# A top-1 expert feed-forward kernel: the second product with its weights standing, and four token sizes for both products

## The chip, the cores and the metric

The kernel runs on one core of one Trainium2 chip. The metric is device time in microseconds, the median of several runs. The profiled execution is one run of the same program with the hardware profiler's records.

## The reference

2048 tokens of 256 numbers (8 x 256 x 256, fp32). For each token:

1. The condition: the token is scaled by a spectral gate, and as four quaternion parts multiplied from the right by a normalized quaternion and from the left by another one taken from its batch row. For the kernel this is one 256 x 256 rotation per token, the same for all.
2. Routing: logits = rotated token x router_w + router_b, softmax, argmax over 8 experts. One expert per token.
3. The expert: h = token x w1[e] + b1[e] (2048 columns), split into a and g (1024 each), u = a * sigmoid(g), y = u x w2[e] + b2[e] (256 columns).
4. out = x + y.

The number of tokens per expert is only known once the logits are there.

## The kernel before

**Stages.** Up to about 38 us the kernel loads x, builds the rotation, computes logits, ranks the tokens by expert, writes the rotated tokens to a buffer in memory (x_rows) and builds index lists (g_idx, s_idx) and control words (ctrl) that hold each expert's size class. Then a loop of eight tiles runs, one expert per tile. Up to three spare tiles would follow for experts with more than 512 tokens; here there are none.

**Precision.** Both products run on pairs of reduced-precision halves: every operand is split in a high part (written by ScalarE as fp32r) and a low part (the rest, by VectorE), and a product is three matmuls: hi x hi, hi x lo, lo x hi.

**One tile.** GpSimd gathers four blocks of 128 rotated tokens into xg by indirect DMA (`gather`, L414), and four blocks of x into y_out (`fetch`, L426). TensorE transposes the blocks that the size class needs (`turn`, L1052), ScalarE and VectorE split the result (xr_hi, xr_lo). The first product (`first_product`, L1082) runs over eight chunks c of 128 hidden columns, for g and a, with w1 standing and the tokens streaming, n columns wide: 96 matmuls per tile, with n from SIZES = (256, 288, 320, 352, 384, 512). ScalarE makes sigmoid(g + b1), VectorE multiplies with (a + b1), and both split the result into u_hi and u_lo, at widths of whole blocks (256, 384 or 512). There are three pairs of PSUM banks for the chunks; the third pair also takes the transposed tokens of the next tile, so `turn_held` (L1062), which stands between the two products of a tile, waits until VectorE has read chunk 5.

The second product (`second_product`, L1127; `row_blocks`, L1110) has u standing, 128 tokens at a time, and w2 streaming, 256 columns: 24 matmuls per block of 128 tokens, 2 or 3 blocks per tile here (21 blocks in all). Its result has tokens on the partitions. VectorE adds b2 (a copy of it on all partitions, b2_all) to the fetched x in y_out during chunk 6 (`add_b2`, L830), and adds the product in two bank-sized adds in chunk 2 of the next tile (`add_rows`, L844). Scatter to the output is by GpSimd's indirect DMA (`scatter`, L444). After the last tile `add_last` (L853) adds in pieces, so that block 1 is scattered while TensorE still works on block 0.

**Order.** GpSimd's order per tile i is: gather(i+1) once tile i is transposed, scatter(i-1) once y_done says so, fetch(i+1). SP loads w1 and w2 of the next tile when the raw weights have been split. ScalarE and VectorE split w1 of the next tile (four parts each) between two tiles, w2 in chunks 2 and 4. TensorE's instructions of a tile are selected by branches on the control word: `by_size` (L1139) is a binary search over the size classes, and its body is unrolled for each of them. Sizes 288 and 320 are one test deeper than 256, 352, 384 and 512. `landing` (L941) and `visit` (L935) are jumps into later code and back that the stream makes during setup.

Of the kernel before, what the change touches and what calls it, by code (L numbers as in the profile page):

```python
# [5 lines left out]
def adaln_moe_ffn_kernel(nc, x, cond, q_right, gate, router_w, router_b, w1, b1, w2, b2, out):  # L6
# [43 lines left out]
    LANDINGS = (0, 1, 2, 3, 5)  # L50
    CONSTS = 9
    BANK = (0, 1, 1, 0)
    PLACE = (0, 0, 1, 1)
# [10 lines left out]
    with ctx:  # L64
# [3 lines left out]
        def ps(name):  # L68
            return ctx.enter_context(nc.psum_tensor(name, [P, 512], F32))
# [26 lines left out]
        b1_t = sb("b1_t", P)  # L96
        b2_all = sb("b2_all", NE * DIM)
# [19 lines left out]
        def early(rows, cols):  # L117
            taken[0] += cols
            return b2_all[0:rows, taken[0] - cols:taken[0]]

        q_rows = sb("q_rows", QD, rows=13)
        b1_rows = early(P, P)
        sgn_l = early(P, 64)
# [54 lines left out]
        y_ps = [ps(f"y{h}_ps") for h in range(2)]  # L178
# [3 lines left out]
        early_ps, late_ps = y_ps  # L182
# [52 lines left out]
        b2_added = sem("b2_added")  # L235
# [9 lines left out]
        mm2_done = sem("mm2_done")  # L245
        outer_done = sem("outer_done")
        last_added = sem("last_added")
        y_done = [sem(f"y_done{h}") for h in range(2)]
# [51 lines left out]
        def _(sp):  # L300
# [4 lines left out]
            sp.dma_start(b1_rows[:, :], b1.rearrange("e (c f) -> (e c) f", f=P)).then_inc(b1_loaded, 16)  # L305

# [26 lines left out]
            for s in range(NSUB):  # L333
                sp.wait_ge(gathered[s], 16)
            sp.dma_start(b2_all[:, :], b2.rearrange("e d -> (e d)").partition_broadcast(P)).then_inc(b2_loaded, 16)
# [10 lines left out]
        def _(pool):  # L346
# [35 lines left out]

            row_bound = pool.to_reg(TOK - 1)
# [91 lines left out]
            def end_blocks(blocks):  # L475

                pool.wait_ge(last_added, 1)
                for s in range(1, min(blocks, 3)):
                    scatter_block(NE - 1, s)
                pool.wait_ge(last_added, 2)  # L480
                scatter_block(NE - 1, 0)
                if blocks == NSUB:
                    pool.wait_ge(last_added, 3)
                    scatter_block(NE - 1, 3)
# [18 lines left out]
        def _(act):  # L503
# [25 lines left out]
            def w2_hi_part(i):  # L529
# [3 lines left out]
                if i > 0:  # L533
                    act.wait_ge(mm2_done, i)
# [14 lines left out]
            nc.scalar.activation(b1_t[:, :], early_ps[:, 0:P], ACT.Copy).then_inc(b1_t_done, 1)  # L549
            for u in range(W1U):  # L550
                w1_hi_part(0, u)

            act.sem_inc(sig_done[NC - 2], 1)
# [27 lines left out]

            def gate_tile(i, e, n):
# [12 lines left out]
                hi_u(i, NC - 1, n)  # L595

# [4 lines left out]
            for e in range(NE):  # L601
                if_blocks(act, this_word(act, word_at), lambda blocks: gate_tile(e, e, blocks * P))
# [9 lines left out]
        def _(dve):  # L612
# [217 lines left out]
            def add_b2(i, e, blocks):  # L830

                if i == 0:
                    dve.wait_ge(b2_loaded, 16)
                dve.wait_ge(x_fetched[i % YB], (i // YB + 1) * NSUB * 16)
                rows = y_out[i % YB][:, 0:blocks * DIM].rearrange("p (s d) -> p s d", s=blocks)
                V.tensor_tensor(rows, rows, b2_all[:, bass.ds(e * DIM, DIM)].unsqueeze(1).to_broadcast([P, blocks, DIM]),
                                ALU.add).then_inc(b2_added, 1)

            def bank_rows(i, h):

                rows = y_out[i % YB][:, :].rearrange("p (s d) -> p s d", s=NSUB)
                return rows[:, 1:3] if h else rows[:, 0:4:3]

            def add_rows(i):  # L844

                dve.wait_ge(mm2_done, i + 1)
                dve.wait_ge(b2_added, i + 1)
                for h in range(2):
                    half = bank_rows(i, h)
                    V.tensor_tensor(half, y_ps[h][:, :].rearrange("p (s d) -> p s d", s=2), half, ALU.add)\  # L850
                        .then_inc(y_done[h], 1)

            def add_last(i, blocks):  # L853

                dve.wait_ge(b2_added, i + 1)
                dve.wait_ge(outer_done, i + 1)
                rows = bank_rows(i, 1)[:, 0:min(blocks - 1, 2)]
                V.tensor_tensor(rows, y_ps[1][:, :].rearrange("p (s d) -> p s d", s=2)[:, 0:min(blocks - 1, 2)], rows,
                                ALU.add).then_inc(last_added, 1)
                dve.wait_ge(mm2_done, i + 1)  # L860
                for a in range(2 if blocks == NSUB else 1):
                    rows = bank_rows(i, 0)[:, a]
                    V.tensor_tensor(rows, y_ps[0][:, a * DIM:(a + 1) * DIM], rows, ALU.add).then_inc(last_added, 1)
# [335 lines left out]
```

## Time and profile before

| what | us |
|---|---|
| median of 3 runs | 216.54 (216.03 to 217.68) |
| the profiled execution | 216.54 |
| its span, first to last instruction | 214.8 |
| TensorE matmul busy | 202.7 (94%) |
| VectorE busy | 158.1 (74%) |
| GpSimd busy | 128.5 (60%) |
| ScalarE busy | 122.3 (57%) |

Times are from the start of the span. PE is TensorE's matmul, PEld its weight load, DVE VectorE, ACT ScalarE, POOL GpSimd. A row in order of time gives start, duration, engine, source line, operation, output<-inputs, shape, count, and in brackets the idle time before it with what ended it. Matmuls are pipelined: their durations overlap, so the price of one is the distance between starts. A full fp32 matmul (L1002) leaves two records, an fp32r one leaves one. The names g_ps and a_ps are the PSUM pairs, y_ps the second product's banks, w_hi and w_lo the split weights.

### The profile page before, as it was taken

What the parts mean: (1) busy time and instruction counts of PE and PEld (TensorE: products, weight loads), DVE (VectorE), ACT (ScalarE), POOL (GpSimd) and SP (SyncE); (2) the same over time, 40 slices, a digit from 0 to 9 for tenths busy, and PEclk for the clock granted to TensorE, in tenths of its full rate; (3) what the DMA queues carried; (4) which work ended last, traced back from release to release, by engine and by line L of the source; (5) the groups of instructions that cost most, each with busy time, mean ns of one, the idle gap of its engine ahead of it and who ended that gap; (6) DMA issues with size and microseconds to landing.
All of it is one profiled execution on the core that took longest, in us unless ns stands there. A gap on an engine that the chain in (4) does not pass through costs nothing.

```text
span 214.8 us, 4367 instructions
## 1 busy us (share of the span) xinstructions
PE 202.7 (94%) x1512; PEld 190.2 (89%) x1513; DVE 158.1 (74%) x308; ACT 122.3 (57%) x206; POOL 128.5 (60%) x163
## 2 busy tenths in 40 slices
PE   7897759999999999999999999999999999999992
PEld 3677624999999999999999999899999999999991
DVE  4818934789846998398889879994898469874960
ACT  2454860485917574477684868473949185745620
POOL 6003467875700878368778878887487818720751
PEclk9999966999999999999999999999999999999998
DMA  5993844879956173957498559827845691820011
GB/s 150 374 360 134 289 143 118 261 232 305 282 162 261 49 256 73 326 163 249 84 320 281 172 148 350 273 75 215 322 130 166 188 314 60 254 44 0 25 40 37
DMA packets 17540, 41.26 MB, mean 192 GB/s; under 512 B 2920, under 2 KB 11241, under 8 KB 15338
## 3 DMA queue, kind: packets, MB, share of 16 engines
q1 hardware_dynamic: 12784, 30.48, 39.8%
q0 software_dynamic: 4512, 10.50, 19.1%
q8 instruction: 7, 0.11, 0.2%
q14 instruction: 19, 0.16, 0.2%
q10 hardware_dynamic: 218, 0.01, 0.1%
HBM read 36.78 MB, written 6.03 MB: 199 GB/s over the span
## 4 chain that ended last, share of the span: by engine, by line
PE 70%; DVE 11%; issue 6%; POOL 6%; DMA 3%; ACT 2%; DVEq 0%; ACTq 0%
PE y_ps L1121 8%; PE y_ps L1122 8%; PE y_ps L1123 8%; PE g_ps L1101 6%; PE g_ps L1106 6%; PE g_ps L1102 6%; PE a_ps L1106 6%; PE a_ps L1102 6%; PE a_ps L1101 6%; DMA xg<-x_rows,g_idx 3%; PE y_ps L931 3%; PE y_ps L926 2%; POOL y_out L429 2%; POOL out_dram L438 2%; DVE arena L821 2%
## 5 line engine op out<-in xcount | busy, mean ns | idle before, releaser
L438 POOL DMA_INDIRECT out_dram<-y_out,s_idx x30 | 43.9, 1465 | 42.5 <-DVE y_out L850 31.7
L573 ACT ACTIVATE arena<-g_ps,b_t 128x384 f32<-128x384 f32 (+1 forms) x64 | 34.4, 538 | 46.9 <-PE g_ps L1106 46.9
L821 DVE SCALAR_TENSOR_TENSOR arena<-a_ps,b_t,arena 128x384 f32<-128x384 f32 (+1 forms) x64 | 36.1, 564 | 29.9 <-PE a_ps L1106 26.9
L1121 PE MATMUL y_ps<-w_hi,u_hi 128*128 128x256 f32 x168 | 48.6, 289 | 0.1
L1122 PE MATMUL y_ps<-w_lo,u_hi 128*128 128x256 f32 x168 | 47.5, 283 | 0.0
L1123 PE MATMUL y_ps<-w_hi,u_lo 128*128 128x256 f32 x168 | 47.5, 282 | 0.0
L429 POOL DMA_INDIRECT y_out<-in_x_dram,g_idx x32 | 41.2, 1287 | 9.8 <-issue 9.5
L417 POOL DMA_INDIRECT xg<-x_rows,g_idx x32 | 35.9, 1122 | 14.5 <-issue 9.1
L712 DVE TENSOR_TENSOR w_lo<-w_raw,w_hi 128x1024 fp32r<-128x1024 f32 x32 | 37.3, 1221 | 5.0 <-DMA xg<-x_rows,g_idx 3.8
L579 ACT ACTIVATE u_hi<-arena 128x384 fp32r<-128x384 f32 (+1 forms) x64 | 30.7, 479 | 15.4 <-DVE arena L821 15.4
L1101 PE MATMUL g_ps<-xr_hi,w_hi 128*128 128x256 f32 (+3 forms) x128 | 36.9, 301 | 0.1
L1102 PE MATMUL g_ps<-xr_hi,w_lo 128*128 128x256 f32 (+3 forms) x128 | 36.6, 299 | 0.0
L1101 PE MATMUL a_ps<-xr_hi,w_hi 128*128 128x256 f32 (+3 forms) x128 | 36.6, 299 | 0.0
L1102 PE MATMUL a_ps<-xr_hi,w_lo 128*128 128x256 f32 (+3 forms) x128 | 36.6, 299 | 0.0
L1121 PEld LDWEIGHTS y_ps<-w_hi,u_hi 128*128 128x128 f32 x168 | 32.1, 191 | 0.8 <-DVE u_lo L827 0.5
L827 DVE TENSOR_TENSOR u_lo<-arena,u_hi 128x384 fp32r<-128x384 f32 (+1 forms) x64 | 32.0, 499 | 1.1 <-ACT u_hi L579 0.2
L1122 PEld LDWEIGHTS y_ps<-w_lo,u_hi 128*128 128x128 f32 x168 | 32.2, 192 | 0.0
L1123 PEld LDWEIGHTS y_ps<-w_hi,u_lo 128*128 128x128 f32 x168 | 32.2, 192 | 0.0
L526 ACT ACTIVATE w_hi<-w_raw 128x1024 fp32r<-128x1024 f32 x32 | 31.2, 1058 | 0.0
L1106 PE MATMUL g_ps<-xr_lo,w_hi 128*128 128x256 f32 (+3 forms) x128 | 28.1, 300 | 0.0
L1106 PE MATMUL a_ps<-xr_lo,w_hi 128*128 128x256 f32 (+3 forms) x128 | 27.9, 299 | 0.0
L1101 PEld LDWEIGHTS g_ps<-xr_hi,w_hi 128*128 128x128 f32 x128 | 24.2, 189 | 0.9 <-issue 0.7
(167 smaller groups left out, 296.2 us busy)
## 6 DMA issues: line engine op xcount, KB each, us to landing
w_raw<-in_L_ffn_w_dram SPq DMA_DIRECT2D x16, 1024.0 KB, 5.8
w_raw<-in_L_ffn_w_dram SPq DMA_DIRECT2D x16, 512.0 KB, 4.7
arena<-in_x_dram SPq DMA_DIRECT2D x4, 512.0 KB, 6.4
x_rows<-arena SPq DMA_DIRECT2D x8, 256.0 KB, 3.0
b_all<-in_L_ffn_b_dram SPq DMA_DIRECT2D x1, 1024.0 KB, 4.7
xg<-x_rows,g_idx POOLq DMA_INDIRECT x32, 6.7
y_out<-in_x_dram,g_idx POOLq DMA_INDIRECT x32, 4.4
out_dram<-y_out,s_idx POOLq DMA_INDIRECT x30, 3.7
```

The costliest lines, as they stand in the source:

```text
L417: nc.gpsimd.indirect_dma_start(out=xg[:, s * DIM:(s + 1) * DIM], out_offset=None, in_=x_rows, in_offset=bass.IndirectOffsetOnAxis(ap=g_idx ...
L429: nc.gpsimd.indirect_dma_start(out=y_out[i % YB][:, s * DIM:(s + 1) * DIM], out_offset=None, in_=x_flat, in_offset=bass.IndirectOffsetOnAx ...
L438: nc.gpsimd.indirect_dma_start(out=out_flat, out_offset=bass.IndirectOffsetOnAxis(ap=s_idx[:, i * NSUB + s:i * NSUB + s + 1], axis=0), in_ ...
L573: nc.scalar.activation(sig[:, c % SIG_RING, 0:n], pair[c % RING][1][:, 0:n], ACT.Sigmoid, bias=b1_t[:, bass.ds(e * (2 * NC) + (NC + c), 1) ...
L712: V.tensor_tensor(unit_of(w1_lo, u), raw_unit(u), unit_of(w1_hi[:, :].bitcast(F32), u), ALU.subtract)\
L821: V.scalar_tensor_tensor(u32[:, c % (8 - SIG_RING), 0:n], pair[c % RING][0][:, 0:n], b1_t[:, bass.ds(e * (2 * NC) + c, 1)], sig[:, c % SIG ...
L1101: T.matmul(dst, w_part(w1_hi, k), xh, start=(k == 0), stop=False)
L1102: T.matmul(dst, w_part(w1_lo, k), xh, start=False, stop=False)
L1106: last = T.matmul(dst, w_part(w1_hi, k), xr_lo[:, k * ITEM:k * ITEM + n], start=False, stop=(k == KH - 1))
L1121: T.matmul(dst, u_hi[:, uv], w2_hi[:, wv], start=first, stop=False)
L1122: T.matmul(dst, u_hi[:, uv], w2_lo[:, wv], start=False, stop=False)
L1123: last = T.matmul(dst, u_lo[:, uv], w2_hi[:, wv], start=False, stop=final)
```

## The change

The second product is turned round: w2 stands and the tokens stream, at the same n as the first product. For each half h of the 256 output columns there are 24 matmuls, 48 per tile. Its result has output columns on the partitions, so ScalarE adds b2 as a per-partition bias while it copies the result to SBUF (`biased`, into yt), and TensorE transposes it back into PSUM (`turn_back`). This takes place before chunk 2 of the next tile's first product, for three blocks whatever the size; after the last tile for four. The add to x becomes one instruction, and scatter waits for that one. SIZES becomes (224, 272, 336, 512) for both products, and ScalarE's and VectorE's widths are the largest size with that number of blocks: 224, 336 or 512. The second product is unrolled by size too, so TensorE goes through `by_size` twice per tile. b2 is loaded as 16 rows of 128 and turned together with b1; the 1 MB broadcast of b2 and `add_b2` go. Fetch and gather stay as they were.

```diff
-    SIZES = (256, 288, 320, 352, 384, 512)
+    SIZES = (224, 272, 336, 512)
     BLOCKS = [(size + P - 1) // P for size in SIZES]
+    WIDTH = {blocks: max(size for size, b in zip(SIZES, BLOCKS) if b == blocks) for blocks in BLOCKS}
+    TURNED = 3
...
+            sp.dma_start(b2_rows[:, :], b2.rearrange("e (h f) -> (e h) f", f=P)).then_inc(b2_loaded, 16)
...
-            sp.dma_start(b2_all[:, :], b2.rearrange("e d -> (e d)").partition_broadcast(P)).then_inc(b2_loaded, 16)
...
+            nc.gpsimd.memset(yt[:, :], 0.0).then_inc(yt_set, 1)
...
             def scatter(i):
-                for s in (0, 3, 1, 2):
-                    if PLACE[s] == 0:
-                        pool.wait_ge(y_done[BANK[s]], i + 2)
+                pool.wait_ge(y_done, i + 2)
+                for s in range(NSUB):
                     scatter_block(i, s)
...
+            FIRST = WIDTH[NSUB - 1]
+            def biased(i, e, h, first, cols, done=None):
+                act.wait_ge(half_done[h], i + 1)
+                put = nc.scalar.activation(yt[:, h * ITEM + first:h * ITEM + cols], y_half[h][:, first:cols], ACT.Identity,
+                                           bias=b2_t[:, bass.ds(e * KH + h, 1)])
+                if done is not None:
+                    put.then_inc(done, 1)
...
                     for u in range(W1U):
                         w1_hi_part(i, u)
+                        if u % 2 == 1:
+                            biased(i - 1, i - 1, u // 2, 0, FIRST, yt_done[u // 2])
...
+            def add_rows(i):
                 dve.wait_ge(x_fetched[i % YB], (i // YB + 1) * NSUB * 16)
+                dve.wait_ge(y_turned, i + 1)
+                rows, y = rows_of(i, 0, NSUB)
+                V.tensor_tensor(rows, y, rows, ALU.add).then_inc(y_done, 1)
             def add_last(i, blocks):
+                dve.wait_ge(x_fetched[i % YB], (i // YB + 1) * NSUB * 16)
+                dve.wait_ge(y_turned, i + 1)
+                for s in range(blocks):
+                    rows, y = rows_of(i, s, 1)
+                    V.tensor_tensor(rows[:, 0], y[:, 0], rows[:, 0], ALU.add).then_inc(last_added, 1)
...
+            def turn_back(subs):
+                for h in range(KH):
+                    for s in subs:
+                        last = T.transpose(y_half[h][:, s * P:(s + 1) * P], yt[:, h * ITEM + s * P:h * ITEM + (s + 1) * P],
+                                           ident[:, :])
+                return last
+            def turn_back_rows(at1, blocks):
+                for h in range(KH):
+                    pe.wait_ge(yt_done[h], at1)
+                turn_back(range(blocks)).then_inc(y_turned, 1)
...
+            def first_product(size, i, at1):
                 n = SIZES[size]
                 for c in range(NC):
+                    if c == 2:
+                        with pe.If(((i - 1) & 15) < NE - 1):
+                            turn_back_rows(at1, TURNED)
...
+            def second_product(size, at1):
+                n = SIZES[size]
                 pe.wait_ge(w2_split, at1)
+                pe.wait_ge(y_done, at1)
+                for h in range(KH):
+                    dst = y_half[h][:, 0:n]
+                    for c in range(NC):
+                        if h == 0:
+                            pe.wait_ge(u_lo_done[c], at1)
+                        wv = slice(c * DIM + h * P, c * DIM + (h + 1) * P)
+                        uv = slice(c * ITEM, c * ITEM + n)
+                        T.matmul(dst, w2_hi[:, wv], u_hi[:, uv], start=(c == 0), stop=False)
+                        T.matmul(dst, w2_lo[:, wv], u_hi[:, uv], start=False, stop=False)
+                        last = T.matmul(dst, w2_hi[:, wv], u_lo[:, uv], start=False, stop=(c == NC - 1))
+                    last.then_inc(half_done[h], 1)
...
-                    by_size(word, 0, len(SIZES) - 1, lambda size: first_product(size, at1))
+                    with pe.If(pe.snap(size_before, min_val=0, max_val=len(SIZES) - 1) >= BLOCKS.index(NSUB)):
+                        turn_back_rest(at1)
+                    by_size(word, 0, len(SIZES) - 1, lambda size: first_and_landing(size, i, at1))
+                    pe.reg_mov(size_before, 0)
                     with pe.If(i < NE - 1):
+                        pe.reg_mov(size_before, f_size(word))
                         after = pe.snap(next_word, min_val=0, max_val=127)
                         pe.wait_ge(pair_free[NC - RING], at1)
                         turn_held(after, next16)
-                    second_product(word, at1)
+                    by_size(word, 0, len(SIZES) - 1, lambda size: second_and_landing(size, at1))
+                    with pe.If(i >= NE - 1):
+                        turn_back_rows(next1, NSUB)
+                    pe.nop()
```

## Rows read from the trace of the kernel before

**Rows 1.** The page: span, busy time of TensorE, its clock in 40 slices.
```profile
span 214.8 us, 4367 instructions
...
PE 202.7 (94%) x1512; PEld 190.2 (89%) x1513; DVE 158.1 (74%) x308; ACT 122.3 (57%) x206; POOL 128.5 (60%) x163
...
PEclk9999966999999999999999999999999999999998
```

**Rows 2.** TensorE in order of time, around the seams of tiles 1 to 4.
```profile
86.02 0.28 PE L1123 MATMUL y_ps<-w_hi,u_lo 128*128 128x256 f32 x1
86.14 0.28 PE L1101 MATMUL g_ps<-xr_hi,w_hi 128*128 128x256 f32 x1
...
97.30 0.28 PE L1102 MATMUL a_ps<-xr_hi,w_lo 128*128 128x256 f32 x1
...
104.29 0.30 PE L1101 MATMUL g_ps<-xr_hi,w_hi 128*128 128x256 f32 x1
...
115.59 0.40 PE L1106 MATMUL a_ps<-xr_lo,w_hi 128*128 128x256 f32 x2
...
122.64 0.28 PE L1123 MATMUL y_ps<-w_hi,u_lo 128*128 128x256 f32 x1
122.98 0.32 PE L1101 MATMUL g_ps<-xr_hi,w_hi 128*128 128x288 f32 x1
...
135.25 0.29 PE L1102 MATMUL a_ps<-xr_hi,w_lo 128*128 128x288 f32 x1
```

**Rows 3.** The same view in tile 1's first product, chunks 0 and 5.
```profile
62.68 0.32 PE L1101 MATMUL a_ps<-xr_hi,w_hi 128*128 128x352 f32 x1
...
72.28 0.32 PE L1101 MATMUL a_ps<-xr_hi,w_hi 128*128 128x352 f32 x1
```

**Rows 4.** The same view in the setup: two transposes, and eight fp32 matmul records.
```profile
23.17 1.06 PE L1002 MATMUL g_ps<-b_all,x_t 128*128 128x128 f32 x8
...
35.84 0.27 PE L1057 MATMUL a_ps<-ident,xg 128*128 128x128 f32 x1
35.95 0.27 PE L1057 MATMUL g_ps<-ident,xg 128*128 128x128 f32 x1
```

**Rows 5.** Groups by line and shape: count | busy us, mean ns | idle before.
```profile
L573 ACT ACTIVATE arena<-g_ps,b_t 128x384 f32<-128x384 f32 x40 | 23.1, 578 | 30.3 <-PE g_ps L1106 30.3
...
L573 ACT ACTIVATE arena<-g_ps,b_t 128x256 f32<-128x256 f32 x24 | 11.3, 470 | 16.7 <-PE g_ps L1106 16.7
...
L850 DVE TENSOR_TENSOR y_out<-y_ps,y_out 128x512 f32<-128x512 f32 x14 | 9.0, 683 | 0.0
...
L858 DVE TENSOR_TENSOR y_out<-y_ps,y_out 128x256 f32<-128x256 f32 x1 | 0.4, 425 | 0.8 <-PE y_ps L1123 0.8
```

**Rows 6.** The chain of waits from tile 2 to tile 3's end.
```profile
91.48 0.61 DVE y_out L850
...
92.36 1.02 POOL out_dram L438
...
108.80 7.42 DMA xg<-x_rows,g_idx
...
116.26 0.33 PE a_ps L1057
```

**Rows 7.** GpSimd in order of time: the first scatter of three rounds.
```profile
111.41 1.02 POOL L438 DMA_INDIRECT out_dram<-y_out,s_idx  x1 [0.30 <-issue]
...
131.51 1.02 POOL L438 DMA_INDIRECT out_dram<-y_out,s_idx  x1 [0.30 <-issue]
...
152.75 1.02 POOL L438 DMA_INDIRECT out_dram<-y_out,s_idx  x1 [2.33 <-DVE y_out L850]
```

**Rows 8.** All engines in order of time at the end of the span.
```profile
208.53 0.99 POOL L438 DMA_INDIRECT out_dram<-y_out,s_idx  x1 [1.94 <-DVE y_out L858]
...
210.32 0.28 PE L1123 MATMUL y_ps<-w_hi,u_lo 128*128 128x256 f32 x1
211.34 0.98 POOL L438 DMA_INDIRECT out_dram<-y_out,s_idx  x1 [1.81 <-DVE y_out L863]
```

More of the change, by code:

```diff
@@ L118, in early @@
             taken[0] += cols
-            return b2_all[0:rows, taken[0] - cols:taken[0]]
+            return scratch[0:rows, taken[0] - cols:taken[0]]
         q_rows = sb("q_rows", QD, rows=13)
         b1_rows = early(P, P)
+        b2_rows = early(KH * NE, P)
         sgn_l = early(P, 64)
@@ L177, in adaln_moe_ffn_kernel @@
         pair = [[ps(f"{ag}{b}_ps") for ag in "ag"] for b in range(RING)]
-        y_ps = [ps(f"y{h}_ps") for h in range(2)]
+        y_ps = ps("y_ps", KH * 512)
+        y_half = [y_ps[:, h * 512:(h + 1) * 512] for h in range(KH)]
         xk_ps = pair[RING - 1]
         turn_ps = pair[0] + pair[1]
-        early_ps, late_ps = y_ps
+        early_ps, late_ps = y_half
         consts_ready = sem("consts_ready")
@@ L475, in end_blocks @@
             def end_blocks(blocks):
-                pool.wait_ge(last_added, 1)
-                for s in range(1, min(blocks, 3)):
+                for s in range(blocks):
+                    pool.wait_ge(last_added, s + 1)
                     scatter_block(NE - 1, s)
[L480 to L484, printed above, removed]
                 for i in range(NE - YB, NE - 1):
@@ L595, in gate_tile @@
                 hi_u(i, NC - 1, n)
+                biased_rest(i, e, n)
+                if i >= NE - 1:
+                    for h in range(KH):
+                        biased(i, e, h, 0, FIRST, yt_done[h])
             act.wait_ge(ctrl_ready, 1)
@@ L844, in add_rows @@
[L844 to L851, printed above, removed]
-            def add_last(i, blocks):
[L855 to L863, printed above, removed]
-                dve.wait_ge(last_added, 3 if blocks == NSUB else 2)
-                for h in range(2):
-                    dve.sem_inc(y_done[h], 1)
+                dve.wait_ge(y_turned, i + 1)
@@ new lines, in add_rows @@
+                rows, y = rows_of(i, 0, NSUB)
+                V.tensor_tensor(rows, y, rows, ALU.add).then_inc(y_done, 1)
+            def add_last(i, blocks):
+                dve.wait_ge(x_fetched[i % YB], (i // YB + 1) * NSUB * 16)
+                dve.wait_ge(y_turned, i + 1)
+                for s in range(blocks):
+                    rows, y = rows_of(i, s, 1)
+                    V.tensor_tensor(rows[:, 0], y[:, 0], rows[:, 0], ALU.add).then_inc(last_added, 1)
+                dve.wait_ge(last_added, blocks)
+                dve.sem_inc(y_done, 1)
@@ L868, in gate_tile @@
             def gate_tile(i, e, blocks):
-                n = blocks * P
+                n = WIDTH[blocks]
                 split_x(i, n)
@@ L1024, in _ @@
             pe.wait_ge(b1_loaded, 16)
-            T.transpose(early_ps[:, 0:P], b1_rows[:, :], ident[:, :]).then_inc(b1_turned, 1)
+            pe.wait_ge(b2_loaded, 16)
+            T.transpose(early_ps[:, 0:P], b1_rows[:, :], ident[:, :])
+            T.matmul(early_ps[:, P:P + KH * NE], b2_rows[:, :], ident[0:KH * NE, 0:KH * NE], start=True, stop=True)\
+                .then_inc(b1_turned, 1)
             landing(1)
@@ L1150, in by_size, with first_and_landing, second_and_landing @@
                     by_size(word, middle, high, body)
+            def first_and_landing(size, i, at1):
+                first_product(size, i, at1)
+                if size in LANDINGS:
+                    landing(LANDINGS.index(size) + 2)
+            def second_and_landing(size, at1):
+                second_product(size, at1)
+                if size == 1:
+                    landing(len(LANDINGS) + 2)
+            pe.wait_ge(yt_set, 1)
+            size_before = pe.alloc_register("size_before")
+            pe.reg_mov(size_before, 0)
             with pe.Fori(0, TAB) as i:
```

89 lines of the change are left out of this document (33 added, 56 removed).

## The prediction

> **What bounds the kernel now.** I read the page's busy table and clock row first [rows 1]: TensorE (PE) is busy 202.7 of 214.8 us, and its clock row shows 9 (the full 2.4 GHz level) in every slice from the eighth on, so in the tile loop a column costs the same everywhere. Then I asked for TensorE's instructions in order of time, at the seams where one product hands over to the next [rows 2]: the last matmul of tile 1's second product starts at 86.02, the first of tile 2's first product at 86.14, one ordinary step later. The reader is to see that the seams are shut. From about 38 us to 210.32 [rows 8] TensorE streams, so what is taken off its matmuls comes off the end unless something else becomes late.
>
> Two things are nearly late already. The seam into tile 4 lasts 0.34 us instead of 0.12 (122.64 to 122.98; the seam into tile 5 is like it) [rows 2]; that size sits one branch deeper in the size selection than tile 2's, so one more branch costs 0.22 us there: the instruction stream has no slack left at a seam. And the chain of waits [rows 6] leaves TensorE once in the loop, from 91.48 to 116.26: the residual add of tile 1, scatter of tile 1 on GpSimd, fetch for tile 3, gather for tile 4, a landing of 7.42 us, then the transposes of tile 4's tokens, for which TensorE was ready at about 115.8 [rows 2]. GpSimd's order of time [rows 7] shows scatters starting at 92.36, 111.41 and 131.51 with no pause but the 0.30 us between descriptors, and a wait again only at 152.75. One GpSimd round (12 indirect DMAs) therefore takes 19.1 to 20.1 us, while tiles 2 and 3 take 18.2 and 18.7 us on TensorE (starts at 86.14, 104.29, 122.98) [rows 2].
>
> **The change, part by part.** Tokens per expert, from evaluating the reference's routing: 308, 336, 181, 195, 258, 268, 327, 175. They fit the sizes seen before (320, 352, 256, 256, 288, 288, 352, 256) and give 336, 336, 224, 224, 272, 272, 336, 224.
>
> *Price of a matmul.* From 62.68 to 72.28 are 60 matmuls of 352 columns, 0.160 us each; from 86.14 to 97.30 are 93 of 256, 0.120 each; from 122.98 to 135.25 are 93 of 288, 0.132 each [rows 2, 3]. So a column costs 0.040/96 = 0.417 ns and a matmul 13.3 ns on top. I take 0.1067 us for 224, 0.1265 for 272 and 0.1535 for 336. The last two lie between rows. 224 lies below all of them: below, the line itself (0.107); above, the nearest narrower stream, full fp32 at 128 columns, whose eight records are 0.112 us apart (1.06 less one duration of 0.27, over seven steps) [rows 4], 0.88 ns per column, so 0.196 us at 224. I take the line, because 256 lies on it and is the nearer row; the upper end is a rival.
>
> The Trainium skill ("TensorE: Matmul & The Clock Gate", Back-to-back issue gap) gives a lone stream's step as columns/2.4 ns plus 2.5 ns. The rows disagree, with 13.3 ns on top; by the page's 2.5 ns the 120 matmuls that the second product loses would be worth 1.3 us less.
>
> *First product.* 96 matmuls per tile; columns summed over tiles fall from 2368 to 2224: 96 x 144 x 0.417 ns = -5.8 us.
>
> *Second product.* Before: 21 token blocks x 24 matmuls x 0.120 = 60.5 us. After: 48 per tile, 48 x (3 x 0.1067 + 2 x 0.1265 + 3 x 0.1535) = 49.6 us. -10.9 us.
>
> *Turning back.* 6 transposes per tile for seven tiles, 0.11 us each (35.84 to 35.95 [rows 4]): +4.6 us, all on TensorE. They wait for the two biased copies on ScalarE. The second copy is released by the last matmul; the transposes stand 24 matmuls (2.6 to 3.7 us) into the next tile, so a copy of about 0.54 us (between the 0.47 and 0.58 of the biased sigmoid rows [rows 5]) is covered, even behind a weight split.
>
> *Seams.* After the second product the stream gains a way out of the size selection, a test for the last tile, a test of the previous size, a register move and a no-op: four times 0.22, about 0.9 us by rows 2. 272 is one branch less deep than 288 was. What hides the rest of a seam today is work that is already queued; I assume that it is so many matmuls, so that shorter ones hide less and longer ones more, and choose 1.1 us per seam after 224, 0.75 after 272, 0.35 after 336: 4.75 over seven seams, less 0.22 twice paid today, +4.3. Bounds: 0 (all hidden) and 7.
>
> *VectorE.* The bias add goes; two adds of 0.68 us become one of 1024 elements, 1.2 us by the slope from 425 ns at 256 to 683 at 512 [rows 5]. Its widths fall from 384 and 256 to 336 and 224. But scatter of a tile, which could start after the first half's add, now waits for the whole: +0.5 us. In a 224 tile VectorE's work between chunks 2 and 5, on which the next tile's transposes wait (ring slot of chunk 5), shrinks less than the matmuls: +0.4 us at tile 2. The 1 MB broadcast of b2 goes and 16 rows of 128 are loaded early: the start waits for neither, so 0. The zeroing of yt is behind GpSimd's early wait for counts: 0.
>
> *GpSimd.* Its 12 DMAs per tile do not change. Tile 2 starts 1.2 us earlier, at 84.9 (tiles 0 and 1: first product +0.6 and -0.6, second -1.3 twice, transposes +0.7, seams +0.7 together), and tile 3 at 103.2. Tile 1's add ends 0.6 us later within tile 2 than before, so scatter starts at 91.8, and tile 4's gather lands 23.9 us later [rows 6], at 115.7. TensorE would be there at 114.3: a wait of 1.4 us where it waits about 0.4 today, +1.0. Thereafter GpSimd is 0.6 us ahead of today, tile 5's gather lands about when it is needed, and tiles 5 to 7 are free of it.
>
> *The tail.* Now: last matmul 210.32, its add, last scatter 211.34, end 214.8 [rows 1, 8]. After: ScalarE's copy (0.54), 0.3 to reach TensorE (an estimate from VectorE's end at 92.09 and GpSimd's start at 92.36 in rows 6), 8 transposes of 0.11 and 0.2 for the last to end, then one block's add as now, and two scatters in turn where one of the two went early before (208.53 [rows 8]), 1.3 us apart. 0.54 + 0.3 + 1.1 + 1.3 = +3.2 us, none of it covered. Bounds 2.5 and 4.5.
>
> *Sum.* -5.8 - 10.9 + 4.6 + 4.3 + 1.0 + 0.4 + 3.2 = -3.2 us. The profiled execution took 216.54 us for its span of 214.8 (1.74 around it), and is itself the median of the runs. 214.8 - 3.2 + 1.74 = **213.3 us**.
>
> **Rivals.**
> 1. *The matmul saving arrives whole.* The added branches hide behind the queue and gathers land in time: -16.7 + 4.6 + 3.2 = -8.9, 207.7 us. For it: at most seams today nothing is lost. Against it: the 0.22 us at tile 4's seam, and rows 6. 15%.
> 2. *GpSimd sets the pace.* If tiles 2 to 5 each take the longer round, 20.1 us, from a start at 84.9, tile 6 starts at 165.3 instead of about 164 in my sum; with landings longer than the 7.42 of rows 6, another 1 to 3 us. 214.5 to 217.5 us, no change. For it: three rounds back to back now [rows 7]. Against it: tiles of 272 and 336 columns stay at 20 us and more. 26%.
> 3. *The narrow stream doesn't run at the line's rate, and the kernel is slower.* No matmul of this reduced-precision type under 256 columns exists in the trace. If 224 columns cost 0.196 us (the rate of rows 4), the 3 x 144 such matmuls cost 432 x 0.089 = 38 us more: about 252 us. It decides from 3.2/432 = 7 ns over 0.107: at 0.114 us the whole gain is gone. For it: only fp32 rows lie below 256. Against it: three widths on one line. 8%.
> 4. *The change doesn't do what it says*: if the counts put the small experts above 224 columns, 272 would be used three times: 144 x 3 x 0.02 = +8.6 us, no gain. The routing is computed from fixed inputs; 1%.
>
> **How the numbers follow.** A measurement of this kernel tells about 1% from no change, so "same" is 214.4 to 218.7 us. My forecast, 211 to 214.4, has 47%; rival 1 15%; rival 2 26%; rivals 3 and 4 9%; stalls of another kind (code fetch at a new branch target, ScalarE late for the transposes), the remaining 3%, are slower too. Faster 0.61 (forecast and most of rival 1), same 0.28 (rival 2 and a little), slower 0.11. The range is 208 to 217.5: below it lies about half of rival 1, above it rivals 3 and 4.
>
> **What would show it.** Steps right: matmuls of 224 columns 0.107 us apart, seams of 0.4 to 1.2 us, transposes in the first product without a gap before them, tile 4's transposes ending a GpSimd chain, 3 us more between the last matmul and the end. Wrong: 224-column steps over 0.114 us; shut seams (then nearer 209); TensorE waiting for ScalarE's copies ahead of the transposes; gather landings that hold tiles 5 and 6 too.

## The result, and the profile after

| kernel | median of its runs, us | before, same chip | ratio to before, 95% interval |
|---|---|---|---|
| the changed kernel | 224.34 (220.97 to 225.88) | 216.11 | 1.030 (1.025 to 1.036) |

It is 3.0% slower. A ratio, here and below, leaves out runs over 1.5% above the fastest of their kernel, while a median is that of all runs, so the two can differ (224.34/216.11 is 1.038). The prediction said 213.3 us, in a range of 208.0 to 217.5. The profiled execution took 222.76 us, with a span of 221.0, 6.2 us longer than before. First the page: span, TensorE's busy time, its clock in 40 slices, and the queue that fetches instructions (packets, MB, share).

```profile
span 221.0 us, 4291 instructions
...
PE 197.0 (89%) x1444; PEld 184.5 (83%) x1445; DVE 146.4 (66%) x293; ACT 125.5 (57%) x222; POOL 123.6 (56%) x162
...
PEclk9967859999999999999999999999999999999996
...
q8 instruction: 10, 0.16, 0.3%
```

TensorE is busy for 5.7 us less than before [rows 1], and yet the span is longer. The clock row tells where: its low slices are the third to the sixth, in the setup; in [rows 1] they are the sixth and seventh alone. The instruction queue moved 10 packets (0.16 MB, so 16 KB each); before it moved 7. TensorE in order of time in the setup, with the idle time before an instruction and what ended it in brackets:

```profile
9.94 0.64 PE L971 MATMUL g_ps<-ident,arena 128*128 128x128 f32 x4
13.71 1.10 PE L971 MATMUL a_ps<-ident,arena 128*128 128x128 f32 x4 [3.12 <-issue]
...
21.54 0.38 PE L1016 MATMUL y_ps<-ident,logits_t 128*128 128x128 f32 x2
24.54 0.44 PE L1016 MATMUL y_ps<-ident,logits_t 128*128 128x128 f32 x2 [2.62 <-issue]
...
46.70 0.39 PE L1131 MATMUL g_ps<-xr_hi,w_hi 128*128 128x336 f32 x1
```

The same view of the kernel before, at the same two steps, between two matmuls of a later one, and at the first matmul of tile 0:

```profile
8.92 0.64 PE L967 MATMUL g_ps<-ident,arena 128*128 128x128 f32 x4
10.26 0.72 PE L967 MATMUL a_ps<-ident,arena 128*128 128x128 f32 x4 [0.69 <-ACT x_t L517]
...
15.71 0.60 PE L1012 MATMUL y_ps<-ident,logits_t 128*128 128x128 f32 x4
...
31.99 3.78 PE L931 MATMUL y_ps<-still 128*128 128x512 f32 x4 [1.90 <-issue]
...
37.86 0.39 PE L1101 MATMUL g_ps<-xr_hi,w_hi 128*128 128x320 f32 x1
```

Twice, for 3.12 and 2.62 us, TensorE waits for nothing that the profile shows ("issue"), where the kernel before waits 0.69 us for ScalarE (at 10.26) and, at the second place (15.71), for nothing. Both are places where the stream makes a `visit`: it jumps to a `landing` in the loop's code and back. The kernel before has one such gap, 1.90 us at 31.99, at its sixth visit; there the changed kernel has 1.12 us (at 41.54). The trace also holds records of TensorE's sequencer, which these views leave out, and they time the jumps. In the changed kernel the jump of the second visit takes 6.07 us (from 7.21, while matmuls issued earlier still run) and that of the third 3.82 us (from 20.41); in the kernel before both take 0.28 us, and only the sixth is long, 1.99 us (0.64 in the changed kernel). In each of the two long jumps packets of the instruction queue are under way (10.88 to 11.88; 20.08 to 21.12 and 21.38 to 22.88). What a gap costs besides itself is seen in the table by stretch (time, then busy time of PE, PEld, DVE, ACT and POOL, then TensorE's granted clock, DMA share and GB/s). Behind the first gap, then behind the second, in the changed kernel:

```profile
13.70:17.70 4.00, 4.00 (x20) 4.00 (x20) 0.17 (x1) 1.60 (x3) 0.00 (x0) 0.50 0.46 160
...
28.00:35.00 7.00, 7.00 (x43) 7.00 (x42) 6.60 (x29) 2.61 (x5) 4.09 (x14) 0.64 0.32 120
```

The kernel before, same view:

```profile
10.30:14.00 3.70, 3.70 (x44) 3.02 (x48) 1.24 (x5) 1.71 (x4) 0.00 (x0) 1.00 1.00 414
...
18.00:25.00 7.00, 5.76 (x51) 5.55 (x51) 6.62 (x31) 3.72 (x8) 4.10 (x14) 1.00 0.52 190
```

The clock is at half (1.2 GHz) after the first gap, and at 0.64 on average in a stretch after the second; the kernel before has 1.00 throughout 10.30 to 25.00. Tile 0 starts at 46.70 instead of 37.86, **8.8 us late**. Counted step by step from start to start, 1.0 us of that is there ahead of the first gap (9.94 against 8.92), the two gaps cost 5.2, the stretches behind them 4.7, and from the sixth visit on 2.1 come back. From tile 0's start the change does what it should: first matmul of tile 0 to last matmul of the loop takes 167.2 us (46.70 to 213.86) against 172.5 (37.86 to 210.32 [rows 8]), **5.3 us less**. From there to the end it takes 7.2 instead of 4.5, **2.7 us more**. 8.8 - 5.3 + 2.7 = 6.2.

In the loop, TensorE in order of time at the first seams between tiles, which answers to [rows 2]:

```profile
93.86 0.32 PE L1154 MATMUL y_ps<-u_lo,w_hi 128*128 128x336 f32 x1
94.29 0.34 PE L1131 MATMUL g_ps<-xr_hi,w_hi 128*128 128x224 f32 x1
...
106.99 0.28 PE L1152 MATMUL y_ps<-u_hi,w_hi 128*128 128x224 f32 x1
...
111.68 0.27 PE L1152 MATMUL y_ps<-u_hi,w_hi 128*128 128x224 f32 x1
...
111.91 0.28 PE L1154 MATMUL y_ps<-u_lo,w_hi 128*128 128x224 f32 x1
113.03 0.34 PE L1131 MATMUL g_ps<-xr_hi,w_hi 128*128 128x224 f32 x1 [0.85 <-issue]
...
124.25 0.39 PE L1136 MATMUL a_ps<-xr_lo,w_hi 128*128 128x224 f32 x2
125.14 0.32 PE L1064 MATMUL a_ps<-ident,xg 128*128 128x128 f32 x1 [0.51 <-DVE arena L844]
```

From 106.99 to 111.68 are 42 steps of 224 columns: 0.1117 us each. The seam after a 336 tile has 0.43 us in place of a step of 0.15, the one after a 224 tile 1.12 in place of 0.11. What fills that second one stands in the sequencer's records, start to start: 0.36 us for the load of a control word (from 111.86), 0.35 for the test of the size before (from 112.22), 0.36 for the size selection (from 112.57). The tile turns (L1064) wait a little, at 125.14 for VectorE.

The chain of waits, which went through GpSimd and a gather in [rows 6], now stays on TensorE through the loop; what stands beside it there is issue, at the seams and one tile turn (start, duration, what):

```profile
112.18 0.85 issue
...
124.64 0.51 issue
131.36 0.99 issue
```

And the end of the span, all engines, beside [rows 8]:

```profile
213.86 0.27 PE L1154 MATMUL y_ps<-u_lo,w_hi 128*128 128x224 f32 x1
214.17 0.54 ACT L588 ACTIVATE yt<-y_ps,b_t 128x336 f32<-128x336 f32 x1 [2.14 <-PE y_ps L1154]
...
214.85 1.06 PE L1093 MATMUL y_ps<-ident,yt 128*128 128x128 f32 x8 [0.72 <-ACT yt L588]
216.02 0.76 DVE L871 TENSOR_TENSOR y_out<-y_ps,y_out 128x256 f32<-128x256 f32 x2 [5.47 <-PE y_ps L1093]
216.72 0.98 POOL L443 DMA_INDIRECT out_dram<-y_out,s_idx  x1 [6.53 <-DVE y_out L871]
218.01 0.99 POOL L443 DMA_INDIRECT out_dram<-y_out,s_idx  x1 [0.30 <-issue]
```

### The profile page after: what moved, and what is told of

The parts are those of the page before. It is cut to its first block, busy times and chain, and to the rows that moved or that the text cites. A ratio compares the mean times of both kernels' runs of the same rounds, so it can differ in the third digit from the quotient of the medians.

```text
span 221.0 us, 4291 instructions
## 1 busy us (share of the span) xinstructions
PE 197.0 (89%) x1444; PEld 184.5 (83%) x1445; DVE 146.4 (66%) x293; ACT 125.5 (57%) x222; POOL 123.6 (56%) x162
## 4 chain that ended last, share of the span: by engine, by line
PE 83%; issue 6%; DMA 4%; DVE 2%; ACT 1%; POOL 1%; DVEq 0%; ACTq 0%
PE g_ps L1131 8%; PE g_ps L1136 8%; PE a_ps L1131 8%; PE y_ps L1152 8%; PE a_ps L1132 8%; PE y_ps L1154 8%; PE y_ps L1153 8%; PE a_ps L1136 8%; PE g_ps L1132 7%; PE y_ps L1093 3%; PE a_ps L1006 3%; DMA xg<-x_rows,g_idx 2%; PE g_ps L1006 2%; PE a_ps L971 1%; PE a_ps L1064 1%
## 5 line engine op out<-in xcount | busy, mean ns | idle before, releaser
L844 DVE SCALAR_TENSOR_TENSOR arena<-a_ps,b_t,arena 128x336 f32<-128x336 f32 (+1 forms) x64 | 33.4, 521 | 34.2 <-PE a_ps L1136 31.0
L574 ACT ACTIVATE arena<-g_ps,b_t 128x336 f32<-128x336 f32 (+1 forms) x64 | 32.2, 503 | 38.4 <-PE g_ps L1136 38.4
L1131 PE MATMUL g_ps<-xr_hi,w_hi 128*128 128x336 f32 (+2 forms) x128 | 36.6, 302 | 4.0 <-issue 3.8
L1152 PE MATMUL y_ps<-u_hi,w_hi 128*128 128x336 f32 (+2 forms) x128 | 38.1, 297 | 0.0
L1153 PE MATMUL y_ps<-u_hi,w_lo 128*128 128x336 f32 (+2 forms) x128 | 37.5, 293 | 0.0
L1154 PE MATMUL y_ps<-u_lo,w_hi 128*128 128x336 f32 (+2 forms) x128 | 37.5, 293 | 0.0
L1132 PE MATMUL a_ps<-xr_hi,w_lo 128*128 128x336 f32 (+2 forms) x128 | 35.5, 293 | 0.0
L1132 PE MATMUL g_ps<-xr_hi,w_lo 128*128 128x336 f32 (+2 forms) x128 | 35.5, 293 | 0.0
L1131 PE MATMUL a_ps<-xr_hi,w_hi 128*128 128x336 f32 (+2 forms) x128 | 35.5, 293 | 0.0
L850 DVE TENSOR_TENSOR u_lo<-arena,u_hi 128x336 fp32r<-128x336 f32 (+1 forms) x64 | 29.2, 456 | 1.2 <-ACT u_hi L580 0.5
```

What stands on the lines that cost most here:

```text
L574: nc.scalar.activation(sig[:, c % SIG_RING, 0:n], pair[c % RING][1][:, 0:n], ACT.Sigmoid, bias=b1_t[:, bass.ds(e * (2 * NC) + (NC + c), 1) ...
L844: V.scalar_tensor_tensor(u32[:, c % (8 - SIG_RING), 0:n], pair[c % RING][0][:, 0:n], b1_t[:, bass.ds(e * (2 * NC) + c, 1)], sig[:, c % SIG ...
L1131: T.matmul(dst, w_part(w1_hi, k), xh, start=(k == 0), stop=False)
L1132: T.matmul(dst, w_part(w1_lo, k), xh, start=False, stop=False)
L1152: T.matmul(dst, w2_hi[:, wv], u_hi[:, uv], start=(c == 0), stop=False)
L1153: T.matmul(dst, w2_lo[:, wv], u_hi[:, uv], start=False, stop=False)
```

## Experiments

The question was first where the 8.8 us of the start come from, then which terms of the sum hold. Positions below are counted in TensorE's program as built (a reduced-precision matmul is two instructions, a full fp32 one four, a transpose two). The changed kernel has its landings 2 to 4 at instructions 735, 947 and 1160, the kernel before at 705, 903 and 1100.

**1. Landings moved (e1_landings_early).** The changed kernel with each landing inside the first product of its size and not behind it:

```diff
                 for c in range(NC):
...
+                    if c == 6 and size in LANDINGS:
+                        landing(LANDINGS.index(size) + 2)
...
             def first_and_landing(size, i, at1):
                 first_product(size, i, at1)
-                if size in LANDINGS:
-                    landing(LANDINGS.index(size) + 2)
```

> The changed kernel with its four landings in the first products moved from the end of each size's code to the place before chunk 6, some 48 instructions earlier; all other setup work of the change stays. Theory (code layout): the setup of the changed kernel is 8.8 us longer because its second and third visit jump to code that isn't there yet (3.1 and 2.6 us without a matmul ahead of L971 and L1016, and TensorE's clock at half for some 15 us behind it); with the landings about where they stood in the kernel before, first product of tile 0 starts at 37 to 39 us instead of 46.7, span about 212, time 213 to 215 us, faster than before by 0.5 to 1.5%. Rival (added setup work: b2's load and transposes, the zeroing of yt, a late load of q): the start stays at 45 to 47 us and the time at 222 to 225.

Measured: 213.01 us, ratio 0.987 (0.983 to 0.991). Its page:

```profile
span 210.0 us, 4299 instructions
...
PEclk9999969999999999999999999999999999999998
...
q8 instruction: 7, 0.11, 0.2%
```

The early stalls and half-clock slices are gone, 7 packets again, the jumps of the second and third visit take 0.28 us each, tile 0 starts at 36.01; loop 166.8 and tail 7.2 us stay as in the changed kernel. The added setup work is not the cause.

**2. The kernel before, padded (e2_before_padded).** Sixteen matmuls that are never executed go into the part of `turn_first` for tiles of four blocks, which no tile takes:

```diff
                     with pe.If(((f_size(word) - low) & 7) < high - low):
+                        if blocks == NSUB:
+                            keep_warm(late_ps, 16)
                         for s in range(blocks - 1):
```

> The kernel before with 16 matmuls (32 instructions) added in the branch for a first tile of four blocks, which is never taken here: nothing more is executed, but all code behind it, the landings included, lies 32 instructions later. Theory (code layout): the second visit, perhaps the third, stalls as in the changed kernel, tile 0 starts 4 to 9 us later, 220 to 225 us. Rival (added setup work): no change, 215 to 217 us, start at 37.9.

Measured: 229.5 us (224.38 to 233.76) against 215.21, ratio 1.044 (1.037 to 1.052). Nothing that is executed differs. The profiled execution, the longest at 233.76 us, has 13 packets in the instruction queue and gaps of 2.9, 2.6 and 5.8 us by issue (at 13.31, 43.66 and 67.37); the jump of its second visit takes 5.86 us.

**3. The first experiment, padded back (e12_e1_padded).** As in 2, with 24 matmuls, behind load_next() of the same part, in the kernel of 1, so that landings 2 to 4 lie at 734, 947 and 1161, where the changed kernel has them.

> The kernel of e1_landings_early with 24 matmuls more that are never executed (48 instructions, in the part for tiles of four blocks that no tile takes), so that landings 2 to 4 lie at instructions 734, 947 and 1161 of TensorE's stream, as in the changed kernel (735, 947, 1160), and not at 686, 899 and 1113. Theory: the stalls of the start come from where the landings lie in the stream and from nothing else; then this kernel stalls like the changed one, tile 0 starts 6 to 10 us later than in e1_landings_early, and the time is 219 to 224. Rival: they come from the order of work around the landings (the landings behind a whole first product, which e1_landings_early moved); then the time stays at 213.

Measured: 225.40 us (221.20 to 226.08), against 214.99 for the kernel before; the fastest of its runs stands at 1.029 of that, and the profiled one took 225.08. Its page, and then TensorE in order of time:

```profile
span 223.4 us, 4299 instructions
...
PEclk9967997859999999999999999999999999999997
...
q8 instruction: 13, 0.21, 0.4%
```
```profile
9.19 0.64 PE L971 MATMUL g_ps<-ident,arena 128*128 128x128 f32 x4
13.38 0.89 PE L971 MATMUL a_ps<-ident,arena 128*128 128x128 f32 x3 [3.55 <-issue]
...
39.91 0.81 PE L930 MATMUL y_ps<-still 128*128 128x512 bf16 x3
45.91 0.62 PE L1135 MATMUL g_ps<-xr_hi,w_hi 128*128 128x336 f32 x1 [5.18 <-issue]
```

The stall at 13.4 is the changed kernel's, at the same step; the second one moved from a setup step to the entry into tile 0, whose first steps of 336 columns then take 0.28 us (and 1.77 us of issue at 65.12 open its second product). By the sequencer's records the second visit's jump takes 5.96 us and a branch of tile 0's size selection 4.95 (from 40.66), while the third visit's takes 0.17. The fastest run is 8 us, the median 12 us slower than the kernel of 1, for 48 instructions that never run: the cause is where code lies in the stream. It is not the landing's position alone: landing 3 lies at 947 here and in the changed kernel, and only there does the jump to it take 3.82 us.

**4. What a visit is worth (e6_before_no_sixth, e7_no_sixth).** The kernel before (its edit is shown), and the kernel of 1, each without the sixth visit and its landing:

```diff
-            visit(6)
...
-    LANDINGS = (0, 1, 2, 3, 5)
+    LANDINGS = (0, 1, 2, 3)
```

> The kernel before without its sixth visit to the loop's code and the landing that belongs to it, nothing else. Theory: that visit is one that stalls in the kernel before too (2.96 us between two warm-up matmuls at 29.03, where an undisturbed step is 0.85), so tile 0 starts 1.5 to 2.8 us earlier and the time is 213.3 to 214.6; then most of the gain of the sizes taken alone was this visit and not the columns. Rival: the stall is hidden behind the gather of tile 0, or the code that it fetched is waited for later in the loop: 215 to 216.

> The changed kernel with landings moved ahead of chunk 6 and without the sixth visit and its landing. Theory: the visit's stall there was 0.5 us and it lies in front of tile 0's transposes, so tile 0 starts 0.5 to 1.5 us earlier: 211.5 to 212.5. Rival: the code that it fetched (the second half of the size selection) is waited for in tile 0 or 1: a gap of 2 to 3 us in the loop, 214 to 216.

Measured: 219.13 us, ratio 1.022 (1.018 to 1.027), for the first: slower, which neither number allowed for, by the rival's mechanism. Tile 0 does start 3.1 us earlier, but the code is then waited for at the start of tile 0's second product (TensorE in order of time), whose 72 matmuls take 0.140 us each where the kernel before has 0.121:

```profile
34.76 0.39 PE L1100 MATMUL g_ps<-xr_hi,w_hi 128*128 128x320 f32 x1 [0.27 <-issue]
...
52.83 0.57 PE L1120 MATMUL y_ps<-w_hi,u_hi 128*128 128x256 f32 x1 [3.10 <-issue]
```

For the second: 212.07 us, ratio 0.988 (0.984 to 0.991), the same as experiment 1 within the intervals. The time is in the range of the theory, but not for its reason: tile 0 starts no earlier (36.03), and the first seam has 2.05 us where experiment 1 has 0.84, a smaller case of the rival's wait. So in these two the sixth visit's stall is a wait paid early for code; left out, it is paid in the loop.

**5. The 224 step (e4_256_for_224, e10_200_for_224).** The kernel of 1 with 256 in place of 224 in SIZES, and (with the edit of 6) 200 in place of 224:

> As e1, with 256 in place of 224. Theory: the 432 narrow matmuls take 0.112 us each at 224 (0.005 more than the line foretold) and 0.120 at 256; against e1 at most 432 x 0.008 = +3.6 us, less what VectorE and GpSimd hide in tiles 2 and 3, so +1.5 to +3.6 us. Rival (GpSimd's rounds set the pace of tiles 2 and 3): within 1 us of e1.

> The kernel of e3_plain_seam with a size of 200 columns in place of 224 (the three small experts hold 175, 181 and 195 tokens); nothing else. Theory: below some 230 columns a matmul of this type takes about 0.112 us whatever its columns, so that 224 gained less than the line gives; then the steps of the small tiles stay at 0.112 us and the time stays within 0.5 us of e3_plain_seam (209). Rival: 224 columns lie 5 ns above the line for another reason and a column still costs 0.417 ns; then 432 steps are 10 ns shorter, 0.102 us, and the time is 4.3 us less, about 204.7.

Measured: 215.64 us, ratio 1.000 (0.996 to 1.005), with 256, and 208.94, ratio 0.975 (0.968 to 0.982), with 200, against 209.07 for the kernel of 6. TensorE in order of time with 200 columns, first and last of 33 steps:

```profile
95.06 0.28 PE L1154 MATMUL y_ps<-u_hi,w_hi 128*128 128x200 f32 x1
...
98.75 0.27 PE L1154 MATMUL y_ps<-u_hi,w_hi 128*128 128x200 f32 x1
```

0.1118 us each, the same as with 224. Between 224 and 200 columns the step doesn't fall: in this stream there is a floor at 0.112 us. Against 256 columns (0.120) the small size gained 2.6 us in the loop (169.4 to 166.8), not the 432 x 13.3 ns = 5.7 us of the line.

**6. The seam (e3_plain_seam).** The kernel of 1 without these lines (the turning back of a fourth block of a 512 tile is left out; there is none here):

```diff
-            size_before = pe.alloc_register("size_before")
-            pe.reg_mov(size_before, 0)
...
-                    with pe.If(pe.snap(size_before, min_val=0, max_val=len(SIZES) - 1) >= BLOCKS.index(NSUB)):
-                        turn_back_rest(at1)
...
-                    pe.reg_mov(size_before, 0)
...
-                        pe.reg_mov(size_before, f_size(word))
...
-                    pe.nop()
```

> The changed kernel with its landings moved ahead of chunk 6, and without the register for the size of the tile before, the test of that size and the no-op at the end of a tile; it leaves out the turning back of a fourth block of a 512 tile, of which there is none here. Theory of the prediction: each further test or branch behind the second product costs some 0.2 us per seam. One test, two register moves and a no-op go: seven seams of 5.1 us together fall to 2 to 3.5, the time to about 210.5 to 211.5. Rival: the seam is set by the two tests that stay (the size selection and the last-tile test) and by how much shorter the queued matmuls are; then the seams stay at 5 us and the time at 213.

Measured: 209.07 us, ratio 0.977 (0.971 to 0.984). The seam from tile 2 to tile 3 (TensorE in order of time), first in the kernel of 1, then here:

```profile
100.69 0.27 PE L1156 MATMUL y_ps<-u_lo,w_hi 128*128 128x224 f32 x1
101.88 0.34 PE L1133 MATMUL g_ps<-xr_hi,w_hi 128*128 128x224 f32 x1 [0.91 <-issue]
```
```profile
99.86 0.28 PE L1156 MATMUL y_ps<-u_lo,w_hi 128*128 128x224 f32 x1
100.65 0.34 PE L1133 MATMUL g_ps<-xr_hi,w_hi 128*128 128x224 f32 x1 [0.51 <-issue]
```

1.19 us against 0.79. Over the seven seams, what lies above a step falls from 5.3 to 2.9 us, 0.34 a seam, and the seams after 336 columns into tiles 2 and 7 shut. The time is below the 210.5 to 211.5 us that the theory gave.

**7. What the tile turn waits for (e8_gpsimd_10_dmas, e9_w2_part_later, e11_both_releases).** The kernel of 1 with 10 indirect DMAs a tile on GpSimd and not 12 (`gather` is shown, `fetch` is cut likewise); the kernel of 6 with VectorE's split of w2 one chunk later; both (in the last tile the split stays at chunk 4):

```diff
-                for s in range(NSUB):
+                for s in range(NSUB if i == 0 or i >= NE else NSUB - 1):
...
-                    if c == 4 and i < NE:
+                    if c == 5 and i < NE:
                         w2_lo_part(i)
```

> The changed kernel with landings moved ahead of chunk 6; GpSimd gathers and fetches three blocks of 128 tokens instead of four for each tile after the first (three for the fetch), so 10 indirect DMAs a tile and not 12; it leaves out the fourth block of a 512 tile, of which there is none here. Theory: GpSimd's round is what the transposes of later tiles wait for (0.3 to 0.7 us each, about 1.7 us together), and two DMAs less shorten it by about 2.6 us, so these waits vanish: about 211.3. Rival: the waits pass on to VectorE's release of the ring slot of chunk 5: the gaps in front of the transposes stay and the time is 212.5 to 213.

> The kernel of e3_plain_seam, in which VectorE splits w2 behind chunk 5 of a tile and not behind chunk 4; nothing else. Theory (new, as two DMAs less on GpSimd changed no wait): the next tile's transposes wait for VectorE's release of chunk 5's ring slot, which stands behind the 2.29 us split of w2; with the split behind that release the gaps of 0.57, 0.79, 0.31 and 0.30 us in front of the transposes of tiles 3 to 6 shrink to the 0.25 us that the branches take: about 1.0 us less than e3_plain_seam, 208.0. Rival: the split then ends too late for the second product, which waits for it: the gaps move behind the transposes, time as e3_plain_seam, 209 or more.

> The kernel of e3_plain_seam with both things that hold the next tile's transposes made earlier: VectorE's split of w2 behind chunk 5 (in the last tile behind chunk 4, as before), and 10 indirect DMAs a tile on GpSimd; it leaves out the fourth block of a 512 tile, of which there is none here. Theory: in tile 4 VectorE's release and GpSimd's gather end within a few tenths of each other, so that either edit alone leaves the other's wait (in e9_w2_part_later the transposes waited 1.4 us for a gather, in e8_gpsimd_10_dmas 0.5 us for VectorE); with both the gaps in front of the transposes of tiles 3 to 6 are a step, and the time is 1.2 to 1.6 us under e3_plain_seam, about 207.6. Rival: a third thing holds them (the branches in front of the transposes): gaps of 0.25 stay and the time is 208.5 to 209.

Measured. GpSimd alone: 212.96 us, ratio 0.992 (0.989 to 0.996), no gap shorter by 0.1 us or more, so that theory falls; TensorE at tile 4's turn, then VectorE ahead of it:

```profile
114.15 0.39 PE L1138 MATMUL a_ps<-xr_lo,w_hi 128*128 128x224 f32 x2
115.05 0.32 PE L1064 MATMUL a_ps<-ident,xg 128*128 128x128 f32 x1 [0.52 <-DVE arena L844]
```
```profile
111.87 2.29 DVE L740 TENSOR_TENSOR w_lo<-w_raw,w_hi 128x2048 fp32r<-128x2048 f32 x1
114.07 0.45 DVE L844 SCALAR_TENSOR_TENSOR arena<-a_ps,b_t,arena 128x224 f32<-128x224 f32 x1
```

The add of chunk 5 (114.07), which frees the ring slot, stands behind the 2.29 us split. Split alone: 211.08 us, ratio 0.982 (0.976 to 0.987), which is not faster than the kernel of 6; 1.5 us of that is a later tile 0 (37.28 against 35.79): in the setup of this execution TensorE waits 1.53 us for a transfer of x (10.80). Three of the four turns no longer wait, but tile 4's waits for its gather, and tile 7's second product waits 0.64 us for the split:

```profile
114.77 0.33 PE L1064 MATMUL a_ps<-ident,xg 128*128 128x128 f32 x1 [1.40 <-DMA xg<-x_rows,g_idx]
```

Both: 208.91 us, ratio 0.973 (0.968 to 0.977). The turns of tiles 3, 5 and 6 have no gap, tile 4's is 0.39 us (111.72 to 112.11), and the profiled span is 206.1 against 207.3 us. By medians the step from the kernel of 6 can't be told from none (208.91 against 209.07). These two and 5's at 200 columns are the fastest of the study, and beat both given kernels.

**8. The sizes alone (e5_sizes_alone).** The kernel before with the four new sizes in both products' selection (the second product as before, in blocks of 128 tokens) and four landings, hence without the sixth visit:

```diff
-    SIZES = (256, 288, 320, 352, 384, 512)
+    SIZES = (224, 272, 336, 512)
...
-    LANDINGS = (0, 1, 2, 3, 5)
+    LANDINGS = (0, 1, 2, 3)
...
-            visit(6)
```

> The kernel before with the four sizes alone (224, 272, 336, 512 for the first product; second product, bias and block widths as before; the sixth visit, whose landing goes, is dropped). Theory: the first product gives 5.8 less 288 x 0.005 = 1.4, so 4.4 us; the second product's 21 blocks stay; the seam into the 272 tiles loses a branch, 0.4 us: 211 to 213 us, less if GpSimd's rounds bind in tiles 2 and 3 (213 to 215). Rival (the sizes bring nothing by themselves): 215.5 to 217.

Measured: 212.71 us, ratio 0.987 (0.982 to 0.992). Of the 4.7 us in the span 2.8 are an earlier tile 0 (35.03): this shorter program does without the sixth visit and shows no wait for code in the loop. The loop gains only 1.8, since tile turns 3 to 6 now wait 0.75 to 1.35 us; tile 4's for a gather (TensorE in order of time):

```profile
113.19 0.33 PE L1056 MATMUL a_ps<-ident,xg 128*128 128x128 f32 x1 [1.08 <-DMA xg<-x_rows,g_idx]
```

## Why the prediction was wrong

**The step that failed** is the term for the start of the kernel: "the start waits for neither, so 0". It asked what the removed and added transfers hold up, which is nothing, and took no account of the change making TensorE's program another one. The runs showed 8.8 us there: jumps to code that is not there yet, and the lower clock behind them. Code fetch at a branch was named only within the 3% of other stalls. [Rows 1] had a sign of it: the clock's 6 in the sixth and seventh slices, in a setup with little idle time, stood beside the gap at the sixth visit, whose jump takes 1.99 us where the others take 0.28, and the prediction did not ask what that gap was. With the code lying well (experiment 1) the same work takes 213.0 us, where 213.3 was forecast; that agreement is partly luck, as the start is then 1.9 us shorter than before (36.01 against 37.86) and the terms below miss in both directions.

**The 224 step.** Taken: 0.107 us by the line; measured 0.1117 (42 steps), 0.1118 at 200 columns. 432 x 5 ns = 2.2 us of the forecast gain were not there. The line holds down to 256 columns and nearly at 272 (0.1256 against 0.1265). Rival 3 was right that the narrow stream leaves the line, and far off in size (0.196). The Trainium skill ("TensorE: Matmul & The Clock Gate", Back-to-back issue gap) lists floors of 25 and 62 ns per matmul, for 1 to 64 columns. No run here goes that narrow; the floor in these runs, at 200 and 224 columns, is 112 ns.

**Seams.** Forecast: 4.75 us over seven seams; measured in the changed kernel 5.1 above a step (0.61, 0.28, 1.02, 1.15, 0.90, 0.88, 0.26). Sizes and order are right (1.1 after 224, 0.75 after 272, 0.35 after 336), and so is the cause, the added tests: experiment 6. With the same tests left there, the seam into a 224 tile is 0.15 us, a step, behind 336 columns and 0.79 behind 224; that queued matmuls hide the rest is the reading of this, no record shows the queue. The price is 0.34 us for one test, two register moves and a no-op, and the sequencer's records have 0.35 for the test with its move. The Trainium skill ("Advanced Engine Details and Errata", Control Flow Timing) gives about 108 ns for a compare-and-branch. The records of the seam at 111.91 have 0.201 us for the one of the test, and 0.077 and 0.070 for the two of the size selection. Rival 1, seams shut, is out.

**The tile turn.** Forecast +1.0 for GpSimd and +0.4 for VectorE. Above a step the four turns wait 1.5 us in the changed kernel and 1.0 in the kernel before, so +0.5. Both chains were named, and their sizes were wrong: experiment 7 shows that VectorE's release of chunk 5's slot holds the turns of tiles 3, 5 and 6, and that at tile 4 GpSimd's gather stands right behind it. Rival 2, GpSimd as the pace, is not what happened: two DMAs less changed no wait. Where the tiles were shortened otherwise (experiment 8), a gather did hold.

**First and second product, turning back.** Apart from the 224 step they came as computed: 336 columns 0.1533 us, transposes 0.109 us, and no gap in front of the turned-back blocks. The loop's forecast was -6.4; with +2.2 for the step, +0.4 for the seams and -0.9 for turns that is -4.7, and -5.3 was measured; two steps of 0.34 us inside the old second product (into 139.39 and 162.23, where a step is 0.12) went with it, which I had not counted.

**The tail.** Forecast +3.2. The last scatter starts 4.15 us after the last matmul instead of 1.02 [rows 8], +3.1; but from there to the end it takes 0.5 us less, so +2.7.

**Still open.** Which rule makes a position good or bad. With landing 2 at 686 and 705 the second visit's jump takes 0.28 us, at 734, 735 and 737 it takes 5.9 to 6.1; for landing 3 position alone does not sort the cases (experiment 3). That a visit runs through where its code has been fetched ahead by the visit before, and waits where a landing lies one packet too far, would fit the packets (7 against 10 and 13), but it is not shown: a sweep of the position was not run. Nor is it shown why the same kernel's runs spread over 2% when it stalls.

## What to carry to other kernels

A change to an unrolled program with jumps moves its code: look for engine idle by "issue" and for the instruction queue's packets, before and after, and give layout a term of its own with both signs: here tile 0 started between 3 us earlier and 9 us later. A kernel tuned with jumps that fetch code ahead has to be measured again after each change of its size. Before narrowing a stream, measure its step at the new width; and where a seam between tiles is shut today, expect shorter instructions to cover less of it.

## What the runs showed of the hardware

- 32 instructions that are never executed made a kernel of 215.2 us take 224.4 to 233.8 (ratio 1.044); 48 others made one of 213.0 us take 221.2 to 226.1.
- A jump into code ahead took 0.28 us at the same visit of one kernel and 6.07 us of another, with packets of the instruction queue under way in the long one.
- A wait for code leaves more than its own time: after 3.1 us of it TensorE's granted clock was 0.50 for the next 4 us.
- A reduced-precision (fp32r) matmul on 128 rows takes 0.112 us at 200 and at 224 columns, 0.120 at 256, 0.126 at 272 and 0.153 at 336.
